# A mixture-of-experts token table: the last tiles by one-hot matmuls, the block order by a selecting matmul

**Trace summary.** The page is one execution under the profiler, slowest core; times in us unless marked ns, Lnnn a source line. Parts: engine busy times, 40 slices in busy tenths (PEclk is TensorE's granted clock), DMA queues, the critical chain, the costliest instruction groups (busy, mean ns, idle before and its releaser), DMA issues.

```text
span 726.8 us, 20634 instructions; the slowest of 8 cores (709.5 to 726.8 us)
## 1 busy us (share of the span) xinstructions
PE 631.1 (87%) x6360; PEld 556.6 (77%) x6360; DVE 549.1 (76%) x2058; ACT 435.7 (60%) x1127; POOL 416.5 (57%) x666
## 2 busy tenths in 40 slices
PE   5999999999986149999999389999999999891657
PEld 3888888888875049999998378888888888671557
DVE  3789898889875446666665278899888888569994
ACT  3888888888863024444444168878887888331521
POOL 5344677766774745555452466778888773320814
PEclk9999999999996569999999789999999999996565
DMA  4222132220000013232236122222111110000000
GB/s 91 57 58 74 45 95 67 54 57 24 22 17 5 8 47 72 71 74 68 71 70 55 37 49 65 78 70 78 48 31 29 34 34 4 3 0 1 0 1 15
DMA packets 38429, 32.31 MB, mean 44 GB/s; under 512 B 9024, under 2 KB 32323, under 8 KB 38323
## 3 DMA queue, kind: packets, MB, share of 16 engines
q1 hardware_dynamic: 30960, 21.33, 11.1%
q0 software_dynamic: 6368, 8.89, 6.6%
q10 hardware_dynamic: 995, 0.77, 0.4%
HBM read 23.79 MB, written 7.18 MB: 43 GB/s over the span
## 4 chain that ended last, share of the span: by engine, by line
PE 75%; DVE 14%; issue 4%; DMA 2%; ACT 1%; POOL 1%; DVEq 1%; another core or an unknown queue 0%; ACTq 0%; POOLq 0%
PE S L976 18%; PE S L1171 9%; PE B L1182 8%; PE B L1015 8%; PE PT L993 7%; PE B L1031 3%; PE B L956 2%; PE B L1009 2%; PE B L966 2%; PE PT L990 2%; PE B L957 2%; DVE E L1427 2%; DMA Xg<-x_rows,order 2%; DVE i L1878 2%; PE B L947 2%
## 5 line engine op out<-in xcount | busy, mean ns | idle before, releaser
L976 PE MATMUL S<-Kbd,G 128*128 128x308 f32 x512 | 163.3, 443 | 3.2 <-ACT G L745 2.8
L745 ACT ACTIVATE G<-B,bq 32x128 f32<-32x128 f32 x256 | 92.0, 360 | 60.1 <-PE B L966 50.1
L617 POOL DMA_INDIRECT Xg<-x_rows,order x71 | 72.5, 1022 | 66.4 <-PE PT L1160 54.2
L1416 DVE TENSOR_REDUCE mx<-S 128x8 f32<-128x616 f32 x128 | 100.1, 782 | 11.7 <-PE S L976 9.9
L1427 DVE TENSOR_TENSOR E<-S,mx 128x512 f32<-128x512 f32 (+1 forms) x256 | 108.5, 466 | 0.2
L976 PEld LDWEIGHTS S<-Kbd,G 128*128 128x128 f32 x512 | 89.0, 193 | 24.5 <-issue 4.0
L775 ACT ACTIVATE PTs<-PT 128x512 f32<-128x512 f32 (+1 forms) x192 | 94.3, 522 | 6.7 <-PE PT L993 3.3
L753 ACT ACTIVATE E<-E 128x616 f32<-128x616 f32 x128 | 91.8, 717 | 6.7 <-DVE E L1427 3.3
L1015 PE MATMUL B<-Vbd,PTs 128*64 128x18 f32 x2048 | 81.3, 211 | 3.4 <-issue 2.1
L1015 PEld LDWEIGHTS B<-Vbd,PTs 128*64 128x64 f32 x2048 | 72.4, 139 | 12.3 <-issue 5.1
L587 POOL DMA_INDIRECT YG<-y_rows,slot_i x64 | 63.0, 985 | 31.8 <-DMA y_rows<-ysb 17.2
(11 more groups left out here) (243 smaller groups left out, 1284.5 us busy)
## 6 DMA issues: line engine op xcount, KB each, us to landing
y_rows<-ysb SPq DMA_DIRECT2D x71, 64.0 KB
w<-in_w SPq DMA_DIRECT2D x16, 256.0 KB
ctxT<-in_ctxT SPq DMA_DIRECT2D x64, 58.0 KB
X<-in_x SPq DMA_DIRECT2D x8, 256.0 KB, 3.1
x_rows<-shared SPq DMA_DIRECT2D x32, 64.0 KB, 1.8
Xg<-x_rows,order POOLq DMA_INDIRECT x71
id_rows<-ids,row_u POOLq DMA_INDIRECT x64
YG<-y_rows,slot_i POOLq DMA_INDIRECT x64
```

The source lines that it names most:

```text
L617: nc.gpsimd.indirect_dma_start(out=Xg[b % NX][:], out_offset=None, in_=x_rows, in_offset=bass.IndirectOffsetOnAxis(ap=order[:, b:b + 1], a ...
L745: cp = nc.scalar.activation(QZ[tile.par][rows, q, :], B6[rows, 0:P], ACT.Identity, bias=bq[l][rows, 0:1])
L976: mm = nc.tensor.matmul(SB[b][:, q % 2, 0:QH * LK], QZ[tile.par][:, q, :], Kbd[tile.par][:].rearrange("p h k -> p (h k)"), start=True, sto ...
L1416: nc.vector.tensor_reduce(m.rearrange("p (q h) -> p q h", q=2), sc, AX.X, ALU.max).then_inc(s["smax_ready"], 1)
```

**Old kernel.**

| | us |
|---|---|
| median of 3 runs | 733.38 |
| lowest, highest | 728.37, 734.16 |
| profiled execution, its own time | 728.65 |
| its span (slowest core, core 3) | 726.8 |
| spans of the eight cores | 709.5 to 726.8 |
| busy: PE, VectorE, ScalarE, GpSimd | 631.1, 549.1, 435.7, 416.5 |

**Computes.**

```python
# x: (32, 128, 128), ctx: (32, 77, 64)
x = x + tanh(g_xattn[0]) * xattn0(layernorm(x), ctx)      # 16 heads
x = x + tanh(g_ffn[0]) * moe(layernorm(x))
x = x + tanh(g_xattn[1]) * xattn1(layernorm(x), ctx)
x = x + tanh(g_ffn[1]) * product_key_ffn(layernorm(x))

def moe(x):                                # 4096 tokens, 8 experts, top 2, 128 -> 512 -> 128
    logits = x @ W_router + b_router
    top_vals, top_idx = top_k(logits, 2)
    w = softmax(top_vals scattered over -inf)
    return sum_e w[:, e] * (relu(x @ W1[e] + b1[e]) @ W2[e] + b2[e])
```

**Change tried.** Tokens of tiles 0 to 27 still go through DRAM; their address is now the slot itself. Tiles 26 and 27 get their slots before the last tile's sums and are sent ahead of the last `route_rstd`. For tiles 28 to 31, slots are split into position (low 7 bits) and row, and one-hot rows of both are made: on GpSimd for tiles 28 and 29, on VectorE for 30 and 31. TensorE multiplies them into a table in PSUM (`TAB_PS`), which is added to the loaded one. Token numbers are held as float less 2048, and the one-hots, the sum and the selection are float16. `order` is then one matmul of that table with a 0/1 matrix `take`, built from the block bases, instead of eight copies by register. `eb` is computed after `order`. The semaphores of these steps are merged into `routed`; 17 columns are added to the constants.

```diff
@@ -403,8 +415,17 @@
         x_rows = nc.dram_tensor("x_rows", [TOKENS, D], F32, kind="Internal").ap()
-        id_rows = nc.dram_tensor("id_rows", [P * RCOLS, 1], U32, kind="Internal").ap()
+        id_rows = nc.dram_tensor("id_rows", [P * RCOLS, 1], F32, kind="Internal").ap()
         y_rows = nc.dram_tensor("y_rows", [BLOCKS * P, D], F32, kind="Internal").ap()
+
+        def hot(eng, t):
+
+            k = t - (TILES - 2 * LATE)
+            for c in range(2):
+                eng.tensor_scalar(id_hot[:, k, c, :], iota_rows[:, 0:P], place[:, 0, c, k:k + 1], parts["ids"][:, t:t + 1],
+                                  ALU.is_equal, ALU.mult)
+                last = eng.tensor_scalar(row_hot[:, k, c, :], iota_rows[:], place[:, 1, c, k:k + 1], None, ALU.is_equal)
+            return last
         LAYERS = 2
...
@@ -470,8 +491,8 @@
                         sp.dma_start(dst, src).then_inc(s["small_loaded"], 16)
-                    sp.wait_ge(s["zeros_set"], 1)
-                    sp.dma_start(id_rows.rearrange("(p c) o -> p (c o)", p=P), id_table[:]).then_inc(s["zero_sent"], 16)
+                    sp.wait_ge(s["consts_set"], 1)
+                    sp.dma_start(id_rows.rearrange("(h p c) o -> p h (c o)", h=2, p=P), id_table[:]).then_inc(s["zero_sent"], 16)
                 if l == 1:
...
@@ -492,8 +513,8 @@
                 if l == 0:
-                    sp.wait_ge(s["id_sent"], 16 * 2 * TILES)
-                    sp.dma_start(id_table[:], id_rows.rearrange("(p c) o -> p (c o)", p=P)).then_inc(s["ids_loaded"], 16)
+                    sp.wait_ge(s["id_sent"], 16 * 2 * (TILES - 2 * LATE))
+                    sp.dma_start(id_table[:], id_rows.rearrange("(h p c) o -> p h (c o)", h=2, p=P)).then_inc(s["ids_loaded"], 16)
             od = out.rearrange("(t p) d -> p t d", p=P)
...
@@ -524,8 +545,8 @@
                 pool.drain()
+            nc.gpsimd.memset(id_table[:], 0.0)
             pool.drain().then_inc(s["consts_set"], 1)
-            nc.gpsimd.memset(id_table[:], 0).then_inc(s["zeros_set"], 1)
             nc.gpsimd.memset(ones16[:], 1.0)
...
@@ -604,12 +625,20 @@
                 for c in range(2):
-                    nc.gpsimd.indirect_dma_start(out=id_rows, out_offset=bass.IndirectOffsetOnAxis(ap=row_u[:, c, t:t + 1], axis=0),
-                                                 in_=ids[:, t:t + 1], in_offset=None).then_inc(s["id_sent"], 16)
+                    nc.gpsimd.indirect_dma_start(out=id_rows, out_offset=bass.IndirectOffsetOnAxis(ap=slot_u[:, c, t:t + 1], axis=0),
+                                                 in_=parts["ids"][:, t:t + 1], in_offset=None).then_inc(s["id_sent"], 16)
+
+            def hot_rows(c):
+
+                pool.wait_ge(s["slots_ready"], c + 1)
+                t0, n = ROUTE_GROUPS[c]
+                for t in range(t0, t0 + n):
+                    last = hot(nc.gpsimd, t)
+                last.then_inc(s["hot_ready"], 1)
             def gather():
-                pool.wait_ge(s["order_ready"], 1)
+                pool.wait_ge(s["routed"], ORDER)
                 for t in range(TILES - NR, TILES):
...
@@ -639,7 +668,8 @@
                     nc.gpsimd.tensor_copy(before[:], parts["before"])
-                    nc.gpsimd.tensor_copy(ids[:], parts["ids"]).then_inc(s["ones_set"], 1)
+                    nc.gpsimd.iota(iota_rows[:], [[1, RCOLS]], base=0, channel_multiplier=0,
+                                   allow_small_or_imprecise_dtypes=True).then_inc(s["ones_set"], 1)
                     for c, base_c in enumerate((CAND_A, 0)):
...
@@ -667,10 +697,10 @@
                 if l == 0:
+                    for t in sends_at(TILES):
+                        send(t)
                     route_rstd(TILES - 1)
-                    for at in range(TILES, TILES + SEND_LAG + 1):
-                        for t in sends_at(at):
-                            send(t)
+                    hot_rows(NGROUPS - 2)
                     gather()
...
@@ -1082,6 +1112,19 @@
                         ranks(c)
+
+                def table(c):
+
+                    if c == NGROUPS - 1:
+                        pe.wait_ge(s["hot_late"], 1)
+                    else:
+                        pe.wait_ge(s["hot_ready"], 1)
+                    late = c - (NGROUPS - LATE)
+                    for h in range(2):
+                        for i, (t, ch) in enumerate((t, ch) for t in range(2 * late, 2 * late + 2) for ch in range(2)):
+                            mm = nc.tensor.matmul(TAB_PS[:, h, :], row_hot[:, t, ch, P * h:P * h + P], id_hot[:, t, ch, :],
+                                                  start=(late == 0 and i == 0), stop=(late == LATE - 1 and i == 3))
+                    mm.then_inc(s["tab_done"], 1)
                 def covariance(c, k0=0, k1=CT):
...
@@ -1152,6 +1195,13 @@
                             turn(at - 2)
+                    pe.wait_ge(s["s_shifted"], TILES * NS)
+                    for c in range(NGROUPS - LATE, NGROUPS):
+                        table(c)
+                    pe.wait_ge(s["tab_added"], 1)
+                    for h in range(2):
+                        mm = nc.tensor.matmul(ORDER_PS, id_all[:, h, :], take[:, h, :], start=(h == 0), stop=(h == 1))
+                    mm.then_inc(s["tab_done"], 1)
                     def turn_x(b):
...
@@ -1516,12 +1566,8 @@
                         maximum(tile + 1, 0)
-                    for c in ranked_last:
-                        slot_split(c)
                     if has(tile + 1):
                         v_rest(tile + 1)
-                    for c in ranked_last:
-                        slot_rows(c)
                     if l == 1 and at == KEYS_AT:
...
@@ -1665,31 +1711,36 @@
                     dve.wait_ge(s["slot_summed"], c + 1)
-                    nc.vector.tensor_copy(slot_u[:, :, ts], slot[:, :, ts]).then_inc(s["slot_ints"], 1)
+                    ints = nc.vector.tensor_copy(slot_u[:, :, ts], slot[:, :, ts])
+                    ints.then_inc(s["slots_ready" if c < NGROUPS - LATE else "slot_ints"], 1)
                 def slot_split(c):
-                    ts, n = group_tiles(c)
-                    dve.wait_ge(s["slot_ints"], c + 1)
-                    nc.vector.tensor_scalar(pos_u[:, :, ts], slot_u[:, :, ts], P - 1, None, ALU.bitwise_and)
-                    nc.vector.tensor_scalar(row_u[:, :, ts], slot_u[:, :, ts], 7, None, ALU.logical_shift_right)\
+                    t0, n = ROUTE_GROUPS[c]
+                    late, k0 = c - (NGROUPS - LATE), t0 - (TILES - 2 * LATE)
+                    dve.wait_ge(s["slot_ints"], late + 1)
+                    nc.vector.tensor_scalar(place_u[:, 0, :, k0:k0 + n], slot_u[:, :, t0:t0 + n], P - 1, None, ALU.bitwise_and)
+                    nc.vector.tensor_scalar(place_u[:, 1, :, k0:k0 + n], slot_u[:, :, t0:t0 + n], 7, None, ALU.logical_shift_right)\
                         .then_inc(s["slot_parts"], 1)
-
-                def slot_rows(c):
-
-                    ts, n = group_tiles(c)
-                    dve.wait_ge(s["slot_parts"], c + 1)
-                    nc.vector.scalar_tensor_tensor(out=row_u[:, :, ts], in0=pos_u[:, :, ts], scalar=float(RCOLS),
-                                                   in1=row_u[:, :, ts], op0=ALU.mult, op1=ALU.add).then_inc(s["slots_ready"], 1)
+                    dve.wait_ge(s["slot_parts"], late + 1)
+                    nc.vector.tensor_copy(place[:, :, :, k0:k0 + n], place_u[:, :, :, k0:k0 + n]).then_inc(s["slots_ready"], 1)
                 def slots(c):
-                    for part in (slot_weigh, slot_sum, slot_cast, slot_split, slot_rows):
-                        part(c)
+                    slot_weigh(c)
+                    slot_sum(c)
+                    slot_cast(c)
+                    if c >= NGROUPS - LATE:
+                        slot_split(c)
                 if l == 0:
...
                 attn_tiles(step)
+                if l == 0:
+                    for c in groups_at(TILES - 1, CHOOSE_LAG):
+                        choice_sums(c)
+                    for c in groups_at(TILES - 1, RANK_LAG):
+                        slots(c)
                 norm_sums(Tile(TILES // 2 - 1, 1))
...
@@ -1702,10 +1753,6 @@
                 if l == 0:
-                    for c in groups_at(TILES - 1, CHOOSE_LAG):
-                        choice_sums(c)
-                    for c in groups_at(TILES - 1, RANK_LAG):
-                        slots(c)
                     for at in range(TILES, TILES + RANK_LAG + 1):
...
@@ -1726,10 +1773,14 @@
                             chosen(c)
-                    nc.vector.memset(order[:], 0)
-                    nc.vector.tensor_tensor(dl[:], top[:, :, 1], top[:, :, 0], ALU.subtract).then_inc(s["dl_ready"], 1)
+                    nc.vector.tensor_tensor(dl[:], top[:, :, 1], top[:, :, 0], ALU.subtract).then_inc(s["routed"], 1)
                     read_ranks(NGROUPS - 1)
                     slots(NGROUPS - 1)
+                    dve.wait_ge(s["ones_set"], 2)
```

(69 more changed lines are left out.)

**Forecast.** With TensorE idle between the last attention tile and first expert block, the routing path there counts in full. An order 7 to 8 us earlier, less the part given back, nets 5.5 to 6.5 us: 727 us, range 720 to 731.

**After the run.** The edit cost 18.4% of the run time.

| | us |
|---|---|
| before, median of 5 runs | 733.38 (728.37 to 791.45) |
| after, median of 5 runs | 862.62 (859.27 to 870.76) |
| ratio, with its 95% interval | 1.1835 (1.1744 to 1.1925) |
| span of the profiled execution (core 3) | 866.0 |

What follows compares the result with a forecast made beforehand.

Steps and rivals of the forecast that it cites:

- Steps of layer 0 lose a few short VectorE operations, which I count as nothing.: In layer 0's steps, a few short VectorE operations go; the effect was counted as nothing.
- The tail: Routing path between last attention tile and first expert block: order at about 250.5 to 251.7, 7 to 8 us earlier.
- The part given back: Start of the expert blocks: first hidden matmul comes about 5.9 us after the order instead of 4.5.
- The net of the tail: Routing path before the first expert block: gain of 5.5 to 6.5 us after the part given back.
- everything later is bound by TensorE and simply moves: After the first hidden matmul: all later work is TensorE-bound and shifts earlier, keeping the net gain of 5.5 to 6.5 us.
- The rival I named: GpSimd's eight one-hots take 2 us each and slow VectorE's; table at 257, 735 us in all; no separate chance given.

**Why the prediction was wrong.**

The prediction was 727 us, a gain of 5.5 to 6.5 us; measured were 862.62 us, 18% more. The step that failed outright was one sentence; two others held only in part.

**The step that failed: "Steps of layer 0 lose a few short VectorE operations, which I count as nothing."** I read the removal of the address computation as the removal of work. What it did was to change where the indirect writes go. Before, token numbers of neighbouring slots were 1,024 bytes apart in memory; after the change they are 4 bytes apart, on all eight cores, from the first send at 76 us to the end of the attention stage. That address is the main cause of the outcome. With it put into the kernel before by itself, the kernel took 882.65 us beside 730.3, in one run each (the table was filled with distinct numbers, so that the gathers stay what they were). With the old address put back into the changed kernel, that took 724.69 us, 0.85% less than before, over ten runs. With the same writes 64 bytes apart, which also spreads them over 16 times as much memory, nothing that one run can show was lost (729.86 beside 730.3).

How it costs time: the packets of the small writes stay at about 10 ns, but the writes land late (the last ones 21.7 us after their issue, against 2.2 before), and plain loads on other queues stall with them. Between 80 and 130 us a packet of core 3's load and store queue held its engine 321 ns instead of 51. The loads of the next tile's context took up to 36.8 us, and TensorE stood still for them. Up to the last ranks core 3 lost 145 us: 116 as idle time of TensorE, and 29 as longer busy time for the same matmuls, at a mean granted clock of 0.79 instead of 0.95. The context loads are 107 us of the chain of waits up to there, and 50 us more are waits with no named releaser. That the stalled loads cost the time is read from the waits and the chain, not tested by a run of its own; and what in the memory system makes close writes slow is not shown by any run here. The Trainium skill (DMA: Bandwidth & Descriptors, Specifications) says that below 512 B the DMA engine does a read-modify-write. Size alone does not decide here: with the same 4-byte writes 64 bytes apart the kernel took 729.86 us, and 1,024 apart 730.3. The same page (Back-pressure in remote DMA) says of transfers between cores that stalled writes stall the source engine's other queues too. The packets here, 321 ns against 51 on a queue that the diff leaves alone, look alike, but these writes go to memory and no run tests the mechanism.

**The tail: right in its mechanism, its gain too small.** I had taken the order of the blocks to come 7 to 8 us earlier, because sends and register reads leave the path. In the changed kernel the stretch from the last ranks to the first gather fell from 16.4 to 9.4 us. With the old address put back the order ended at 248.6 instead of 258.3, 9.7 us earlier and before my 250.5 to 251.7, since the stretch began 1.5 us earlier (240.74 against 242.20) and the expert counts took 1.7 us and not 2.5 to 3.7. VectorE's eight one-hot operations took 2.6 us instead of 1.8. I had also said that the table can be loaded long before it is needed. With the old address its load was issued 10.2 us before the finished table was read (237.4 and 247.58); with the new one it was issued at 393.56, and VectorE waited 1.15 us for it.

**The part given back: right.** I had said that the first hidden matmul would follow the order by 5.9 us, because the block experts and the weight copy now come after it. It followed by 6.0 us (248.62 to 254.63), with the old address in place.

**The net of the tail: right in number with the old address, and partly by luck.** 5.5 to 6.5 us were forecast, 6.2 us measured (3.9 to 8.6 by the interval). But two errors cancelled. On core 3 the first hidden matmul came 8.4 us earlier, more than I had forecast. Then the step "everything later is bound by TensorE and simply moves" missed by 2.6 us: the last block's store came only 5.8 us earlier (400.2 against 406.0). The last gather took 11.2 us to land instead of 9.6, and the 41 matmuls behind it took 6.9 us instead of 5.3, at a granted clock of 0.78 instead of 1.00. This is one profiled execution of each, and why the gather and the clock differed is not tested.

**The rival I named: not it.** I feared that GpSimd's one-hots would take 2 us each, for 735 us in all. With the old address put back they took 0.78 to 0.95 us, the last ended at 245.2, and the table was read at 247.58. The way to the other side that mattered was not on my list.

**What to carry to other kernels.**

When a change touches the index of an indirect write, work out how far apart in memory the writes of one instruction fall, before and after, as carefully as the instructions that go. Dense packing of 4-byte results was the worst layout here: try small scattered writes 64 bytes or more apart, and turn the table after the load if need be, which TensorE did here in 1.2 us. A slow stage whose loads stall although the diff leaves them alone can be a sign of another queue's traffic. And an experiment that leaves data out must keep the data-dependent traffic after it: zeros in an index table became a second slowdown that looked like the first.

**What the runs showed of the hardware.**

- Indirect writes of 128 numbers of 4 bytes, two per tile, on eight cores: 1,024 or 64 bytes apart 730 us, 16 bytes apart 762.67, 4 bytes apart 882.65, one run each. Their own packets stay at about 10 ns; the packets of the load queue go from 50 to 60 ns to 189 to 435 with the address alone changed to 4 bytes apart, and stay at 49 to 65 with 64.
- At 16 bytes the load queue's packets were longer on all eight cores (62 to 76 ns against 46 to 55), but only cores 2 and 3 lost time (753.9 and 760.9 us against 711.6 to 727.3).
- Gathers that mostly read one row are slow as well: with zeros instead of distinct numbers in the index table, and nothing else changed, the kernel with its writes 64 bytes apart took 851.86 us instead of 729.86 (one run each), and the 71 gathers of core 3 took 248.6 us instead of 131.6.
